# A split-precision adjacency product becomes a plain fp32 product in two 64-column halves of TensorE, with 4 MB loads

**Profile.** The page is one execution under the profiler, slowest core; times in us unless marked ns, Lnnn a source line. Parts: engine busy times, 40 slices in busy tenths (PEclk is TensorE's granted clock), DMA queues, the critical chain, the costliest instruction groups (busy, mean ns, idle before and its releaser), DMA issues. The chain is left out here.

```text
span 668.8 us, 7134 instructions
## 1 busy us (share of the span) xinstructions
PE 559.8 (84%) x2176; PEld 396.0 (59%) x2176; DVE 620.6 (93%) x409; ACT 500.8 (75%) x279; POOL 57.1 (9%) x41
## 2 busy tenths in 40 slices
PE   0299989798879988899887988879887898889986
PEld 0276657565566656666565655756656665566664
DVE  3799998999999999999999999899999999999996
ACT  0798778777877777777787777877778777877783
POOL 0000000500021000300004000040000300021030
PEclk9999998999999998999998999889999899998988
DMA  8999999999999999999999999999999999999991
GB/s 355 424 421 422 420 421 421 421 423 419 423 422 422 422 422 423 421 422 422 422 423 421 423 421 422 422 422 423 423 420 421 423 422 422 423 421 421 422 402 67
DMA packets 39639, 274.83 MB, mean 411 GB/s; under 512 B 4465, under 2 KB 4593, under 8 KB 7121
## 3 DMA queue, kind: packets, MB, share of 16 engines
q1 hardware_dynamic: 39024, 272.78, 98.2%
q0 software_dynamic: 608, 1.97, 0.7%
HBM read 272.63 MB, written 2.10 MB: 411 GB/s over the span
## 5 line engine op out<-in xcount | busy, mean ns | idle before, releaser
L270 DVE TENSOR_TENSOR low<-raw,high 128x2048 fp32r<-128x2048 f32 x252 | 578.3, 2338 | 26.1 <-ACT high L215 25.2
L215 ACT CAST high<-raw 128x2048 fp32r<-128x2048 f32 x252 | 480.0, 1911 | 138.7 <-DMA raw<-adj_dram 108.8
L353 PE MATMUL acc<-high,weights 128*128 128x512 f32 x1024 | 362.5, 426 | 92.4 <-DVE low L270 83.9
L353 PE MATMUL acc<-low,weights 128*128 128x512 f32 x1024 | 338.5, 402 | 0.0
L353 PEld LDWEIGHTS acc<-high,weights 128*128 128x128 f32 x1024 | 184.3, 194 | 207.2 <-DVE low L270 175.8
L353 PEld LDWEIGHTS acc<-low,weights 128*128 128x128 f32 x1024 | 199.0, 194 | 45.4
L184 POOL TENSOR_TENSOR centred<-rows,mean 128x512 f32<-128x512 f32 (+1 forms) x8 | 9.9, 1243 | 579.5 <-DVE mean L301 579.5
L179 POOL TENSOR_TENSOR rstd<-var_eps,minus_half 128x8 f32<-128x8 f32 (+1 forms) x9 | 30.2, 3355 | 22.1 <-DVE var_eps L304 22.1
L384 PE MATMUL turned<-join,sums 128*128 128x64 f32 x128 | 16.7, 284 | 10.6 <-ACT sums L226 10.6
L384 PEld LDWEIGHTS turned<-join,sums 128*128 128x128 f32 x128 | 15.5, 196 | 14.2 <-ACT sums L226 14.1
L209 ACT CAST weights<-dropped 128x4096 fp32r<-128x4096 f32 x1 | 3.6, 3605 | 16.0 <-DVE dropped L260 16.0
(11 more groups left out here) (17 smaller groups left out, 12.5 us busy)
## 6 DMA issues: line engine op xcount, KB each, us to landing
raw<-adj_dram SPq DMA_DIRECT2D x252, 1024.0 KB, 15.2
raw<-adj_dram SPq DMA_DIRECT2D x16, 256.0 KB, 12.3
dropped<-u_dram SPq DMA_DIRECT2D x1, 2048.0 KB, 7.8
x_sb<-x_dram SPq DMA_DIRECT2D x1, 2048.0 KB, 12.2
out_dram<-normed POOLq DMA_DIRECT2D x7, 256.0 KB, 6.4
out_dram<-normed POOLq DMA_DIRECT2D x1, 128.0 KB, 5.5
out_dram<-normed SPq DMA_DIRECT2D x1, 128.0 KB, 1.8
```

Of the source, the lines that this page charges most:

```text
L215: nc.scalar.copy(high[:, s % SPLITS, :], raw[:, s, :]).then_inc(high_ready, 1)
L270: nc.vector.tensor_tensor(low[:, s % SPLITS, :], raw[:, s, :], high[:, s % SPLITS, :].bitcast(fp32), ALU.subtract).then_inc(low_ready, 1)
L353: last = nc.tensor.matmul(acc[:, bank * BANK:(bank + 1) * BANK], weights[:, k, :], split[:, buffer, start + n * BANK:start + (n + 1) * BAN ...
```

**Starting point.**

- time, median of 3: 670.98 us (670.68 to 671.33)
- the profiled execution: its span on the core (its own device time is not recorded beside it): 668.8 us
- VectorE busy: 620.6 us, 93%
- TensorE busy (matmul): 559.8 us, 84%
- ScalarE busy: 500.8 us, 75%
- mean granted TensorE clock: 0.968
- moved by DMA: 274.83 MB, mean 411 GB/s

**Computes.**

```python
keep = (u >= 0.1).astype(x.dtype)
x_drop = x * keep / (1.0 - 0.1)
y = x + jnp.matmul(adj, x_drop)
m = jnp.mean(y, axis=-1, keepdims=True)
v = jnp.var(y, axis=-1, keepdims=True)
out = (y - m) / jnp.sqrt(v + 1e-5)
```

**Change tried.** The split into `high` and `low` is gone, and with it ScalarE's and VectorE's work on every piece. TensorE multiplies the raw fp32 piece with the fp32 dropped features, which are 64 columns wide. The two 512-row halves of a block go to PSUM partitions 0 to 63 and 64 to 127 of one bank, with the features held in the matching 64 columns of the array, so a chunk takes two fp32 matmuls of 512 columns. Pieces are 4 MB (eight chunks) in four buffers, and a buffer is loaded again once TensorE has multiplied it; the last piece comes in parts of 4, 2, 1 and 1 chunks. A block is turned with four fp32 matmuls against a 128 x 128 identity. Mean and variance come from `bn_aggr`, VectorE writes the normalised rows one chunk at a time, GpSimd keeps only the power, ScalarE's queue stores each block of 256 KB, and the last block is no longer cut in two. The host lays `adj` out to match.

In the diff, "..." marks lines left out, most of them removed lines that stand in the listing above.

```diff
@@ -21,22 +7,17 @@
 D = 64
 CHUNKS = N // P
 BANK = 512
-HALVES = 2
-BLOCK = HALVES * BANK
+TILES = 2
+TURNS = BANK // P
+BLOCK = TILES * BANK
 BLOCKS = N // BLOCK
-CHUNKS_PER_BLOCK = BLOCK // P
-CHUNKS_PER_HALF = CHUNKS_PER_BLOCK // HALVES
...
+GROUP = TURNS * TILES
+PER_PIECE = 8
+PIECES = CHUNKS // PER_PIECE
+LAST = BLOCKS * PIECES - 1
+SLOTS = 4
+ROUNDS = PIECES // SLOTS
+FINE = [(0, 4), (4, 6), (6, 7), (7, 8)]
 DMA = 16
 P_DROP = 0.1
...
         x_sb = sbuf("x_sb", [P, CHUNKS, D])
         dropped = sbuf("dropped", [P, CHUNKS, D])
-        weights = sbuf("weights", [P, CHUNKS, 2 * D], fp32r)
-        raw = sbuf("raw", [P, SLOTS, PIECE])
...
+        raw = sbuf("raw", [P, SLOTS, PER_PIECE, BLOCK])
+        eye = sbuf("eye", [P, P])
+        sums = sbuf("sums", [P, BANK])
+        rows = sbuf("rows", [P, GROUP, D])
+        stats = sbuf("stats", [P, GROUP, 6])
+        moments = sbuf("moments", [P, GROUP, 2])
+        var_eps = sbuf("var_eps", [P, GROUP])
+        minus_half = sbuf("minus_half", [P, GROUP])
+        rstd = sbuf("rstd", [P, GROUP])
+        normed = sbuf("normed", [P, GROUP, D])
+        acc = psum("acc", [P, BANK])
+        turned = psum("turned", [P, GROUP, D])
...
         @block.sync
         def _(sp):
             sp.dma_start(dropped[:, :, :], u_dram).then_inc(u_loaded, DMA)
             sp.dma_start(x_sb[:, :, :], x_dram).then_inc(x_loaded, DMA)
             for s in range(SLOTS):
-                sp.dma_start(raw[:, s, :], adj[s]).then_inc(raw_loaded[s], DMA)
-            def load(g, s):
-                sp.wait_ge(low_ready, (g - 1) * SLOTS + s + 1)
-                sp.dma_start(raw[:, s, :], adj[g * SLOTS + s]).then_inc(raw_loaded[s], DMA)
-            with sp.Fori(1, BLOCKS * GROUPS - 1) as g:
+                sp.dma_start(raw[:, s, :, :], adj[s]).then_inc(raw_loaded[s], DMA)
+            rounds = BLOCKS * ROUNDS
+            with sp.Fori(1, rounds - 1) as g:
                 for s in range(SLOTS):
-                    load(g, s)
-            for s in range(SLOTS - FINE_PIECES):
...
+                    sp.wait_ge(multiplied, (g - 1) * SLOTS + s + 1)
+                    sp.dma_start(raw[:, s, :, :], adj[g * SLOTS + s]).then_inc(raw_loaded[s], DMA)
+            for s in range(SLOTS - 1):
+                sp.wait_ge(multiplied, (rounds - 2) * SLOTS + s + 1)
+                sp.dma_start(raw[:, s, :, :], adj[(rounds - 1) * SLOTS + s]).then_inc(raw_loaded[s], DMA)
+            sp.wait_ge(multiplied, LAST - SLOTS + 1)
+            for f, (c0, c1) in enumerate(FINE):
+                sp.dma_start(raw[:, SLOTS - 1, c0:c1, :],
+                             adj[LAST][:, c0 * BLOCK:c1 * BLOCK]).then_inc(fine_loaded[f], DMA)
+        @block.tensor
+        def _(pe):
+            def multiply(i, c0, c1):
+                for j in range(c0, c1):
+                    c = i * PER_PIECE + j
+                    for t in range(TILES):
+                        last = nc.tensor.matmul(acc[t * D:(t + 1) * D, :], dropped[:, c, :],
+                                                raw[:, i % SLOTS, j, t * BANK:(t + 1) * BANK],
+                                                start=(c == 0), stop=(c == CHUNKS - 1))
+                return last
+            def turn(b):
+                pe.wait_ge(sums_ready, b + 1)
+                for i in range(TURNS):
+                    last = nc.tensor.matmul(turned[:, i * TILES:(i + 1) * TILES, :],
+                                            sums[:, i * P:(i + 1) * P], eye[:, :], start=True, stop=True)
+                last.then_inc(block_turned, 1)
+            pe.wait_ge(x_dropped, 1)
+            pe.wait_ge(eye_ready, 1)
+            with pe.Fori(0, BLOCKS - 1) as b:
+                for i in range(PIECES):
+                    pe.wait_ge(raw_loaded[i % SLOTS], (b * ROUNDS + i // SLOTS + 1) * DMA)
+                    multiply(i, 0, PER_PIECE).then_inc(multiplied, 1)
+                turn(b)
+            for i in range(PIECES - 1):
+                pe.wait_ge(raw_loaded[i % SLOTS], ((BLOCKS - 1) * ROUNDS + i // SLOTS + 1) * DMA)
+                multiply(i, 0, PER_PIECE).then_inc(multiplied, 1)
+            for f, (c0, c1) in enumerate(FINE):
+                pe.wait_ge(fine_loaded[f], DMA)
+                last = multiply(PIECES - 1, c0, c1)
+            last.then_inc(multiplied, 1)
+            turn(BLOCKS - 1)
         @block.scalar
         def _(act):
-            act.wait_ge(x_dropped, 1)
-            nc.scalar.copy(weights[:, :, 0:D], dropped[:, :, :]).then_inc(weights_high, 1)
...
+            def take_sums(b):
+                act.wait_ge(multiplied, (b + 1) * PIECES)
+                if b:
+                    act.wait_ge(rows_ready, b)
+                nc.scalar.copy(sums[:, :], acc[:, :]).then_inc(sums_ready, 1)
+            def store(b):
+                act.wait_ge(normed_ready, b + 1)
+                act.dma_start(out_dram[:, b * GROUP * D:(b + 1) * GROUP * D],
+                              normed[:, :, :]).then_inc(out_stored, DMA)
+            for b in range(BLOCKS):
+                take_sums(b)
+                store(b)
+            act.wait_ge(out_stored, BLOCKS * DMA)
         @block.vector
         def _(dve):
@@ -259,150 +162,44 @@
             dve.wait_ge(x_loaded, DMA)
             nc.vector.tensor_tensor(dropped[:, :, :], dropped[:, :, :], x_sb[:, :, :],
                                     ALU.mult).then_inc(x_dropped, 1)
-            dve.wait_ge(weights_high, 1)
-            nc.vector.tensor_tensor(weights[:, :, D:2 * D], dropped[:, :, :],
...
+            for b in range(BLOCKS):
+                if b:
+                    dve.wait_ge(normed_ready, b)
+                dve.wait_ge(block_turned, b + 1)
+                nc.vector.tensor_tensor(rows[:, :, :], turned[:, :, :], x_sb[:, b * GROUP:(b + 1) * GROUP, :],
                                         ALU.add).then_inc(rows_ready, 1)
-                dve.wait_ge(rows_ready, n + 1)
-                for i in range(c.start, c.stop):
+                dve.wait_ge(rows_ready, b + 1)
+                for i in range(GROUP):
                     last = nc.vector.bn_stats(stats[:, i, :], rows[:, i, :])
                 last.then_inc(stats_ready, 1)
-                dve.wait_ge(stats_ready, n + 1)
-                nc.vector.tensor_tensor(mean[:, c], stats[:, c, 1], stats[:, c, 4], ALU.add)
...
+                dve.wait_ge(stats_ready, b + 1)
+                for i in range(GROUP):
+                    last = nc.vector.bn_aggr(moments[:, i, :], stats[:, i, :])
+                last.then_inc(moments_ready, 1)
+                dve.wait_ge(moments_ready, b + 1)
+                nc.vector.tensor_scalar(var_eps[:, :], moments[:, :, 1], EPS, None,
                                         ALU.add).then_inc(var_ready, 1)
-            def middle_block(b, used):
-                with dve.Fori(1, GROUPS) as g:
...
+                dve.wait_ge(rstd_ready, b + 1)
+                if b:
+                    dve.wait_ge(out_stored, b * DMA)
+                for i in range(GROUP):
+                    last = nc.vector.tensor_scalar(normed[:, i, :], rows[:, i, :], moments[:, i, 0:1],
+                                                   rstd[:, i:i + 1], ALU.subtract, ALU.mult)
+                last.then_inc(normed_ready, 1)
+        @block.gpsimd
+        def _(pool):
+            nc.gpsimd.memset(minus_half[:, :], -0.5).then_inc(minus_half_ready, 1)
+            nc.gpsimd.memset(eye[:, :], 0.0).then_inc(eye_zeroed, 1)
+            pool.wait_ge(eye_zeroed, 1)
+            nc.gpsimd.affine_select(out=eye[:, :], in_=eye[:, :], compare_op=ALU.not_equal, fill=1.0,
+                                    base=0, pattern=[[-1, P]], channel_multiplier=1).then_inc(eye_ready, 1)
+            pool.wait_ge(minus_half_ready, 1)
+            for b in range(BLOCKS):
+                pool.wait_ge(var_ready, b + 1)
+                nc.gpsimd.tensor_tensor(rstd[:, :], var_eps[:, :], minus_half[:, :],
+                                        ALU.pow).then_inc(rstd_ready, 1)
 def kernel(x, adj, L0_gnn_u):
@@ -412,15 +209,12 @@
-    by_block = np.asarray(adj).reshape(P, BLOCKS, HALVES, CHUNKS_PER_HALF, P, CHUNKS)
-    full = by_block[:, :-1].reshape(P, BLOCKS - 1, CHUNKS_PER_BLOCK, P, PIECES, K_PER_PIECE)
-    full = full.transpose(1, 4, 3, 5, 2, 0).reshape(-1, P, PIECE)
-    last = by_block[:, -1].reshape(P, HALVES, CHUNKS_PER_HALF, P, PIECES // HALVES, K_PER_HALF_PIECE)
-    last = last.transpose(1, 4, 3, 5, 2, 0).reshape(-1, P, PIECE)
+    by_row = np.asarray(adj).reshape(P, BLOCKS, TURNS, TILES, P, PIECES, PER_PIECE)
+    pieces = by_row.transpose(1, 5, 4, 6, 3, 2, 0)
     arrays = {
         "x_dram": np.ascontiguousarray(x),
         "u_dram": np.ascontiguousarray(L0_gnn_u),
-        "adj_dram": np.concatenate([full, last]),
+        "adj_dram": np.ascontiguousarray(pieces).reshape(BLOCKS * PIECES, P, PER_PIECE * BLOCK),
     }
     nc = bacc.Bacc("TRN2", target_bir_lowering=False, num_devices=1)
     fp32 = mybir.dt.float32
```

(170 more changed lines are left out.)

11 lines of the change are left out of this document (removed).

**Forecast.** Transfers were taken as the bound: ending at about 653 us, plus 4.5 us TensorE lag and 10.5 us epilogue, a span near 668; less the gain from longer runs, plus 2 us from span to time, gave 666 us, range 651 to 684.

**Effect.** New time over old: 0.982, so faster.

The changed kernel takes 658.47 us (median of 4, 657.53 to 659.25) where the kernel before took 670.83 us beside it: a ratio of 0.982, 95% interval 0.980 to 0.983, so 12.4 us or 1.8% faster.

What follows compares the result with a forecast made beforehand.

Steps and rivals of the forecast that it cites:

- the size of the rate gain: Steady transfers: runs of 32 KB instead of 8 KB raise the rate about half a per cent to one; 1% is 6 us.
- The bound: Slices 2 to 37: full DMA engines at 420 to 424 GB/s set the time; VectorE, ScalarE and TensorE keep pace.
- The two column halves: Each chunk's matmuls: halves side by side cost 0.91 us, under 1.24 us of DMA; without overlap 1.82 us, about 965 us total.
- The end: After the stream: transfers over at about 653 us, then TensorE's lag and a longer, whole-block epilogue; span near 668 us.
- the sum of the epilogue: After the last matmul: copy 0.6, turning about 1.3, twice the rows, a 256 KB store; 10.5 us for 7.7.
- the lag of TensorE: Last pieces: 4 MB before the last multiplied by 651 us; TensorE ends about 4.5 us behind the last byte, formerly 6.
- its structure: Whole kernel: removing the splits but not the bytes gives a span near 668 us, so nothing from the structure alone.

**Why the prediction had the direction right and the gain too small.**

**The main cause.** The kernel is bound by its transfers before and after, and the gain is a higher transfer rate from longer contiguous runs: 32 KB per partition instead of 8 KB. In the steady stretch the rate went from 422 to 432 GB/s. With runs of 8 KB put back into the changed kernel the rate was 422 again and the time 672.0 us with 1 MB loads and 671.7 us with 4 MB loads, against 658.5 us. So the long runs are worth about 13.5 us, and everything else in the change costs about 1.2 us, which leaves the measured 12.4 us. The time lay inside the predicted range, but the gain was 12.4 us where about 5 were forecast.

**What a run costs.** The profile's page gives it, from the line of SyncE's queue. The share times the span times 16 engines is the packets' time: 0.982 x 668.8 x 16 = 10,508 us for 39,024 packets before, 0.965 x 657.5 x 16 = 10,152 us for 9,936 after. The bytes are the same to 0.1%, so 29,088 packets fewer saved 356 us, or 12 ns for each packet. (3,232 of them were writes of 4 bytes that signal a load's completion, at 9 to 10 ns each.) The changed kernel with short runs gives 12 ns by the same sum with 1 MB loads, and 13 with 4 MB loads, where only the data packets differ. In the trace an 8 KB packet takes 313.5 ns on average and a 32 KB packet 1216 ns, which is 12.5 ns beside 37.6 ns for each KB (of 1024 bytes). The Trainium skill, DMA: Bandwidth & Descriptors, "Why small descriptors are slow (HBM only)", gives a fixed overhead of about 3 cycles a packet; with its one cycle for 32 bytes, and a run taken for a packet, runs of 8 KB lose 1.2% and of 32 KB 0.3%, an estimated gain of 0.9%. The measured gain of 2.4% is larger, and the measurement decides.

**The step that failed: the size of the rate gain.** The prediction said that longer runs might raise the rate by half a per cent to one, worth 3 to 6 us. It was 2.4%, which by the experiments is 13.5 us. It was a guess where the trace of the kernel before had the numbers. Its last 4 MB were loaded in runs of 2 KB, and moved more slowly than the 422 GB/s of the steady stretch with 8 KB (the last three numbers are granted clock, DMA share and GB/s):

```profile
650.00:652.00 2.00, 1.91 (x9) 1.27 (x8) 2.00 (x4) 1.88 (x5) 0.00 (x0) 1.00 1.06 390
652.00:654.00 2.00, 2.00 (x10) 1.66 (x9) 2.00 (x4) 1.83 (x3) 0.00 (x0) 1.00 1.03 378
```

If each run adds a fixed time c, then 1/390 - 1/422 = c (1/2 - 1/8), and 1/422 - c (1/8 - 1/32) gives 431 GB/s for 32 KB; with 378 in place of 390 it gives 435. The end of a stream is a rough place to read a rate, but 432 was measured. The packet records of that trace say the same: on average 87.3 ns for 2 KB and 313.5 for 8 KB make 11.9 ns beside 37.7 for each KB, so 1218 ns for 32 KB, where the changed kernel took 1216. Packet times alone overstate the gain in rate, as 4 x 313.5 is 3.1% more than 1216. The predicted 666 us missed by 7.5 us, and this one term more than accounts for it; the end of the kernel, below, went the other way.

**The bound: right.** The prediction took the transfers as the limit and the split as work beside them. With nearly the whole traffic of the split put back beside the changed kernel (VectorE 90 us of 100, ScalarE 79) the time was 659.2 us and the rate 431 GB/s. Taking away 578 us of VectorE's and 480 us of ScalarE's work brought no time: with runs of 8 KB and without that work the kernel took 672.0 us, against 670.8 before. (In the 40 slices one of those that the prediction calls 420 to 424 GB/s reads 419, which changes nothing.)

**The two column halves: right.** The prediction let them work side by side and priced a chunk at 0.91 us; it was 0.86. (Its step of 0.228 us for an fp32r matmul is the mean distance of 20 starts, from 651.74 to 656.30 us in the kernel before.) With both halves of a block in the same 64 columns the kernel took 935.6 us (one execution) and TensorE was busy for 95% of the span. This is what the change rests on: without it the change would have made the kernel 39% slower than it was. The Trainium skill, TensorEngine Tiling (Array Packing), "Key Properties", says that different tiles can load weights and multiply in parallel; the trace agrees, with two loads and two matmul records in each step of 0.43 us where the kernel with one column half has one of each. The Trainium skill, FP8 and Floating Point Precision, "TensorE Precision Notes", gives true fp32 four passes through the array; the trace agrees, as the two records of 0.43 us of an fp32 matmul are together 3.8 times the 0.228 us of an fp32r matmul.

**The end: the sum of the epilogue was right, the lag of TensorE was short.** The prediction had the last multiplication 4.5 us behind the last byte (the point where the transfers fade out) and 10.5 us of epilogue. The epilogue took 10.8. The lag was 7.8 us; two things in the trace add up to the difference. The next to last 4 MB piece landed only at 631.0, 8 us ahead of the last byte and not 10, so TensorE had the 16 chunks of two pieces to do without a pause. In the kernel that read 8 KB runs in 4 MB loads, where the granted clock was 1.00 (2.4 GHz) over these two pieces, they took 13.95 us, which makes a lag of about 6. And in the profiled execution of the changed kernel the granted clock was 0.74 on average between 631.0 and 633.0 us and 0.51 from there to 635.4, the lower level of 1.2 GHz; the same 64 records took 15.65 us, 1.7 us more. TensorE had sat idle for 2.6 us before that, but it had also done so before the pieces at 592.2 and 601.9 us, which took the 7.09 us of full clock, so what brought the clock down here stays open. Of the four executions two took 657.5 and 657.7 us and two 659.2, a distance like this 1.7 us; as only one of the slower was traced, it is not shown that the clock is the difference. With 8 KB runs in 1 MB loads the lag was 6 us as well, 1.5 more than predicted. This fits that the change without its long runs came out 1.2 us slower, where the prediction had its structure worth nothing.

**What to carry to other kernels.**

When the DMA engines are full, look at packets and not only at bytes: multiply a queue's share by the span and 16, compare two run lengths, and price the fixed part. Here it was 12 to 13 ns a packet, so that going from 8 KB to 32 KB runs was worth 2%; it was the length of a partition's contiguous run in memory that counted; with 8 KB runs, four times larger and fewer loads changed nothing (671.7 against 672.0 us). A transfer of short runs at the edge of the same kernel, as the last 4 MB here, can give the second run length. Taking work off engines that keep pace beside a full DMA brought no time by itself here, but it can free the buffer space that longer runs need: without `high`, `low` and the split weights, 96 KB per partition, there was room here for 128 KB of raw pieces instead of 64.

**What the runs showed of the hardware that was not expected.**

- One core alone took 432 GB/s from HBM over hundreds of microseconds with 32 KB runs, and exactly 422 in each of three kernels with 8 KB runs, whatever the other engines did. The Trainium skill, DMA: Bandwidth & Descriptors, "Specifications", names a fabric ceiling of 435 GB/s; the trace's means over 100 us, 431 and 432, stay just under it, while single slices of 16 us read up to 443.
- The granted TensorE clock was 0.997 on average where the array was kept busy in one column half, with pauses of 2.4 us at the ends of blocks alone, and 0.949 in the changed kernel, which waited between pieces. Away from the end this showed no cost: the DMA engines stayed full, and with the split's traffic beside it, at a mean clock of 0.921 in the profiled execution, the time was 659.2 us, within the spread of the runs.
